# Fewer value copies on ScalarE's queue, and the last second norm ahead of all Gelus

## What was changed

ScalarE's queue carries only the fourth window of each step from step 4 on (12 copies); SyncE's carries the other 52, in order. ScalarE's square, Ln and Exp of the last chunk stand before the first Gelu, and one load of the Gelu table follows them where three loads stood. TensorE's centre and variance of the last chunk stand ahead of the second `hidden`.

```
-        WIN_SP, WIN_ACT = (0, 1), (2, 3)
+        FIRST_SHARED = 4
 ...
-                for j in WIN_SP:
+                for j in range(TPG if u < FIRST_SHARED else TPG - 1):
                     fetch_window(sp_, u, j)
 ...
-                if k in (0, 5):
-                    act.wait_ge(s_vrows[k // 5], 16)
-                for w_ in ((0, 1) if k == 0 else (k + 1,)):
-                    if w_ < NU:
-                        for j in WIN_ACT:
-                            fetch_window(act, w_, j)
+                if k == 5:
+                    act.wait_ge(s_vrows[1], 16)
+                if FIRST_SHARED <= k + 1 < NU:
+                    if k + 1 == FIRST_SHARED:
+                        act.wait_ge(s_vrows[0], 16)
+                    fetch_window(act, k + 1, TPG - 1)
 ...
+            norm_squares(ln[1], 3, CHUNKS[3], bank(7)[:, CHUNK:2 * CHUNK]).then_inc(ln[1]["sq"], 1)
+            norm_scale(ln[1], 3, CHUNKS[3], bank(7)[:, 0:CHUNK])
             act.preload_act_table_set("gelu_and_others")
 ...
             gelu(1, 0)
-            norm_squares(ln[1], 3, CHUNKS[3], bank(7)[:, CHUNK:2 * CHUNK]).then_inc(ln[1]["sq"], 1)
             gelu(1, 1)
-            act.preload_act_table_set("natural_log_exp_and_others")
-            norm_scale(ln[1], 3, CHUNKS[3], bank(7)[:, 0:CHUNK])
-            act.preload_act_table_set("gelu_and_others")
             gelu(2, 0)
             gelu(2, 1)
 ...
             project_out(3, 0)
             project_out(3, 1)
+            centre(3)
+            variance(3)
             hidden(1)
-            centre(3)
             output(0, 0)
-            variance(3)
             output(0, 1)
             output(1, 0)
             output(1, 1)
```

## What the kernel has to compute

```
def _L3_conv_ref(x, ...):
    h = _neighborhood_attention(_layernorm(x, norm1_g, norm1_b), ...)   # 7 x 7 windows, 4 heads
    x = x + h
    y = _layernorm(x, norm2_g, norm2_b)
    y = jax.nn.gelu(y @ fc1_w + fc1_b, approximate=False)
    y = y @ fc2_w + fc2_b
    return x + y
```

## Where the time went without the edit

| what | us |
|---|---|
| time, median of 3 runs (224.0 to 224.9) | 224.56 |
| the profiled execution's own time | 220.94 |
| its span in the profile | 218.8 |
| TensorE busy / VectorE / ScalarE / GpSimd | 188.0 / 150.9 / 116.7 / 60.2 |
| second keys product (TensorE, L1208, from 149.22) | 1.12 |
| last chunk: centre (TensorE, from 208.83) | 0.70 |
| last chunk: square (ScalarE, from 209.56) | 0.38 |
| last chunk: variance (TensorE, from 210.44) | 0.70 |
| last chunk: Ln and Exp (ScalarE, from 211.84) | 0.47 and 0.42 |
| outputs of the first two parts (TensorE, 209.46 to 210.51 and 211.07 to 212.55) | 1.05 and 1.48 |

### Profiler output for the unedited kernel

The page is one execution under the profiler, slowest core; times in us unless marked ns, Lnnn a source line. Parts: engine busy times, 40 slices in busy tenths (PEclk is TensorE's granted clock), DMA queues, the critical chain, the costliest instruction groups (busy, mean ns, idle before and its releaser), DMA issues.

```text
span 218.8 us, 5257 instructions
## 1 busy us (share of the span) xinstructions
PE 188.0 (86%) x2246; PEld 103.6 (47%) x2246; DVE 150.9 (69%) x210; ACT 116.7 (53%) x186; POOL 60.2 (28%) x48
## 2 busy tenths in 40 slices
PE   7999979960996993788998999787989999999983
PEld 6333334320522120223675664264868878787721
DVE  1283999999999999987633416358586776875312
ACT  0455799385380942315202653863566463564983
POOL 2045506235235064100000000006455444644000
PEclk9999999967699998599999999999999999999999
DMA  6910000000000000000000000014333311010002
GB/s 167 394 77 0 0 0 0 3 0 0 0 0 1 1 0 0 0 0 0 3 0 0 0 3 0 0 48 137 95 106 95 104 44 40 25 40 3 3 0 96
DMA packets 9845, 8.13 MB, mean 37 GB/s; under 512 B 864, under 2 KB 8544, under 8 KB 9824
## 3 DMA queue, kind: packets, MB, share of 16 engines
q1 hardware_dynamic: 6304, 6.18, 8.6%
q10 hardware_dynamic: 3520, 1.64, 2.6%
HBM read 6.77 MB, written 1.05 MB: 36 GB/s over the span
## 4 chain that ended last, share of the span: by engine, by line
PE 38%; ACT 11%; DVE 7%; issue 3%; ACTq 2%; DVEq 0%
PE ps L1262 5%; PE ps L925 5%; PE ps L1281 4%; PE ps L1285 4%; PE ps L1299 3%; ACTq L301 2%; PE ps L1247 2%; DVE bt L696 2%; PE ps L1154 2%; PE ps L1171 2%; ACT GC L534 1%; ACT xbuf L573 1%; DVE xc L727 1%; ACT x L504 1%; ACT yb L583 1%
## 5 line engine op out<-in xcount | busy, mean ns | idle before, releaser
L355 POOL TENSOR_TENSOR xbuf<-xbuf,nmx 128x400 f32<-128x400 f32 x32 | 27.0, 854 | 86.4 <-DVE nmx L877 86.4
L1020 PE MATMUL ps<-yb,cs 128*128 128x512 f32 x32 | 26.5, 959 | 14.4 <-POOL yb L347 13.0
L347 POOL TENSOR_TENSOR yb<-xc,GC 128x1024 f32<-128x1024 f32 x7 | 23.8, 3397 | 38.6 <-DVE xc L709 38.6
L425 ACT ACTIVATE dA<-dd,Adb,An 128x1024 f32<-128x1024 f32 x8 | 13.9, 1737 | 19.2 <-DVE dd L684 11.9
L1020 PEld LDWEIGHTS ps<-yb,cs 128*128 128x128 f32 x32 | 7.2, 248 | 31.8 <-POOL yb L347 19.2
L696 DVE SCALAR_TENSOR_TENSOR bt<-dd,we,GC 128x1024 f32<-128x1024 f32 x8 | 21.3, 2664 | 0.1
L925 PE MATMUL ps<-cs 128*128 128x128 f32 (+1 forms) x56 | 17.9, 430 | 0.0
L877 DVE TENSOR_REDUCE nmx<-xbuf 128x4 f32<-128x400 f32 x32 | 17.7, 558 | 0.0
L1262 PE MATMUL ps<-cs,xbuf 128*100 128x128 f32 x128 | 17.4, 278 | 0.1
L868 DVE TENSOR_TENSOR xbuf<-ps,bias 128x400 f32<-128x400 f32 x32 | 16.8, 565 | 0.9 <-PE ps L1247 0.8
L573 ACT ACTIVATE xbuf<-ps 100x512 f32<-100x512 f32 x32 | 17.2, 590 | 0.2
(11 more groups left out here) (202 smaller groups left out, 337.8 us busy)
## 6 DMA issues: line engine op xcount, KB each, us to landing
xbuf<-xrows SPq DMA_DIRECT2D x4, 272.0 KB, 7.0
GC<-vrows ACTq DMA_DIRECT2D x16, 50.0 KB
GC<-vrows SPq DMA_DIRECT2D x16, 50.0 KB
ud<-vrows SPq DMA_DIRECT2D x16, 50.0 KB
ud<-vrows ACTq DMA_DIRECT2D x16, 50.0 KB
bias<-rpbx SPq DMA_DIRECT2D x1, 600.0 KB, 8.8
wl<-wlate SPq DMA_DIRECT2D x1, 566.5 KB, 7.0
cs<-consts SPq DMA_DIRECT2D x1, 538.0 KB, 7.8
```

The costliest lines, as they stand in the source:

```text
L347: pool.tensor_tensor(perm(yb[:, g % 2, :], False, False), perm(xc[:, g % 2, :], False, False), perm(Cs[:, i, :], jp == 1, False), ALU.mult ...
L355: pool.tensor_tensor(s3, s3, nmx[:, n % 4, :].unsqueeze(2).to_broadcast([P, TPG, NK]), ALU.add).then_inc(s_sub, 1)
L1020: last = mm(bank(2 * jp + hf), w("ident"), yv[:, rows[hf], :], start=False, stop=(g % ND == ND - 1), skip_group_check=True)
```

## Timing with the edit

The kernel now needs 3.2% more time.

| | before | after |
|---|---|---|
| time, median of 6 runs | 224.16 us (220.34 to 224.9) | 228.87 us (226.42 to 231.66) |
| ratio of comparable runs | | 1.0322, 95% interval 1.0196 to 1.0447 |
| profiled execution, its span | 220.94, 218.8 us | 231.66, 228.5 us |
| first values product to the steady stretch | 142.32 to 166.59: 24.27 us | 145.37 to 170.36: 24.99 us |
| last residual to third Gelus (starts) | 208.07 to 214.14: 6.07 us | 211.86 to 223.90: 12.04 us |

The changed kernel is slower, by 3.2% and by 2.0 to 4.5% by the interval. Both kernels show a faster and a slower state, and the ratio compares the executions in the faster one alone, two before (220.34 and 221.64 us, mean 220.99) and four after (226.42 to 229.32 us, mean 228.10), while the profiled execution after is a slower one.

A forecast was written before the change was run, and what follows sets the result against it. TensorE was taken never to stop between attention's start and the tail, so a shift at the start reaches the tail whole. Sum: 224.56 - 0.3 (start) + 4.2 (tail order) + 0.3 (clock), about 228.7 us, range 226.8 to 230.8.

The forecast's parts named there:

- The order of the tail: Tail behind attention's last chunk: first Gelus wait for the whole second norm, third Gelu 3.4 to 4.6 us later; 4.2 summed.
- Two loads removed: Tail: two of three table loads go, 1.28 us each; counted in full (2.6 us) only in the case for about 220.6 us.
- The clock behind the gap: Tail: TensorE idles some 4.4 us, and a lower granted clock after it may add up to 1 us; 0.3 summed.
- The start of attention: Attention's first steps: keys up to 1.45 us earlier, SyncE's four windows per step barely in time; 0.3 us gained.

## Afterwards

### Why the prediction had the direction and most of the price, and where it was too small

The main cause is the new order of the tail: the first Gelus wait for the last chunk's whole norm, which costs 4.23 us by itself, and TensorE stands idle for 4.4 us meanwhile, which costs 1.2 to 1.7 us more through its lower clock behind the gap. With the tail's order changed alone the kernel took 227.14 us, ratio 1.0294 (1.0192 to 1.0397); with the copies moved alone 224.63 us, ratio 1.0014 (0.9927 to 1.0101). The prediction said slower, by 4.1 us to 228.7, and at most 230.8. The ratio of comparable runs, 1.0322, puts the changed kernel at 224.56 x 1.0322 = 231.8 us, 7.2 us slower, and the traces of before and after add 6.7 us in the two changed stages. That the median of 228.87 us lies beside the forecast is luck: two terms of the sum were too small, both in the same direction. Its terms, one by one:

- **The order of the tail: right.** It was said that the first Gelus, which had run while TensorE projected, would wait for the whole norm, and that the outputs of the first two parts would no longer fit under a wait: 3.4 to 4.6 us, taken as 4.2. With TensorE kept busy in the gap, so that its clock stayed at 1.00, the tail from the last residual to the third Gelus took 10.30 us against 6.07 before: 4.23 us. In that trace the chain is norm 3.38, load 1.31, first Gelus 2.17, second hidden product to third 2.66, third hidden product 0.78, hand-overs included; the forecast was a little short on the norm, 3.2 us, as it took centre and variance at 0.65 us each where the rows have 0.70. Before, the first Gelus had ended at 208.13, 0.06 us after the residual started.
- **Two loads removed: no gain behind the residual.** Two of three loads went, and the prediction left one in the new chain. Of the two, the one at 212.78 had run to 214.06 beside the third hidden product, which ended at 214.11; only the one at 210.54 had lain on the path. The load that stayed had run at 204.72, while TensorE projected, and now stands behind the norm, from 215.25. So one load lies between the last residual and the third Gelus in either kernel. The change saves 2.56 us of ScalarE's time and still costs 4.23 us of the path, as the batch of Gelus cannot start before the slowest of its inputs. The Trainium skill, page "ScalarE: Activation LUTs", section "Table sets: the hidden batching unit", has the rule behind such a change: batch activation calls by set. The same page of the Trainium skill, section "What ACT_TABLE_LOAD costs", gives 1283 ns for the load and about 2.66 us for a switch with a drain. The traces agree with the first (1.28 us) and not with the second: from the end of Exp at 215.23 to the start of Gelu at 216.54 the whole switch took 1.31 us, and that is what holds here.
- **The clock behind the gap: mis-sized, and the step that failed most.** The prediction saw the gap of 4.4 us and the lower clock, allowed up to 1 us and put 0.3 into the sum. The gap was 4.4 us, the granted clock fell inside it and stood at 0.50 from 218.70 to 222.60; the second hidden product took 1.24 us and not 0.71, the stretch from it to the third 3.89 us and not 2.66, and the third up to its Gelus 1.30 us and not 0.78. That is 1.75 us by these rows, and 1.74 us against the run that kept TensorE busy in the gap with spare products. In two other kernels with the same gap the price was 1.5 and 1.2 us, so even the least lies above the 1 us allowed.
- **The start of attention: the wrong sign.** A gain of 0.3 us was forecast, from keys that come up to 1.45 us earlier. The keys did start right behind their product, 0.04 us after its end, but the first weighing of the values came only 0.14 us earlier within the stage, and the stage took 24.99 us against 24.27. In the two other traces with the same copies, with the old tail and with spare products in the gap, it took 25.17 and 24.84 us, and with the copies as before and the tail's order changed 24.87, of which 0.52 is a halt that the profile does not explain. So the traces show no gain and a loss of about 0.6 to 0.9 us against 24.27; the kernel's time with the copies moved alone cannot tell it from nothing. It had been said that four copies of 0.79 us fit just into a step of 3.2 us, so that the windows land barely in time; they land late. The second weighing started 0.99 us after the last exponential that it needs, with only the windows of its step left to wait for. With ScalarE taking the fourth window from step 1 on, and not from step 4, the stage took 24.37 us, in one trace.

So 4.2 us for the order came out as 4.23, 0.3 for the clock as 1.74 and a gain of 0.3 at the start as a loss of 0.72 in the traces of before and after: 6.7 us in place of 4.2.

Of the Trainium skill, page "DMA: Bandwidth & Descriptors", the section "Issuing engines are not separate DMA queues" bears on this last point: starting transfers from several engines saves only the time that a sequencer needs to start them. The traces fit that: one issue took 0.75 us (median) on either queue, but 21 in a row on SyncE's took 17.66 us, 0.84 us each, and four of those, 3.4 us, are longer than a step of 3.2 us.

### What to carry to other kernels

The table load that ran beside another engine's product cost nothing here; before loads are merged by pulling work ahead, ask which input of the merged batch comes last and what the batch used to hide. Where a new order opens a gap on TensorE, price the work behind the gap at the lower clock, by rows that show it (here 1.24 us for a product of 0.71), and not as a small allowance; if TensorE has products to spare, filling the gap took 1.2 to 1.7 us off the tail here. A queue that takes over another's transfers has to keep the pace of the steps with its issues alone, or it becomes the new wait.

### What the runs showed that was not expected

The stretch ahead of attention, the same instructions in all six traces, ended near one of two times: the first product of attention's values started at 142.1 to 142.3 us in four of them (before; the tail's order changed alone; spare products in the gap; ScalarE taking the fourth window from step 1 on) and at 145.4 to 145.5 in two (after; the copies moved alone). The granted clock from 98 to 142 us was 1.00 in the four and 0.92 in the two; in these it stood at 0.56 and 0.57 from 114 to 120 us, where TensorE was busy throughout. So 3 us of a single trace's difference can come from a stretch that nobody changed. Why the clock dips there in some executions stays open.

The clock's return differs as well. Behind the same gap of 4.4 us the third hidden product took 1.24 us in the changed kernel, 1.00 us with the tail's order changed alone and 0.71 us with ScalarE taking the fourth window from step 1 on. The tail took 12.04, 11.81 and 11.53 us, that is 1.2 to 1.7 us above the 10.30 us of the kernel that kept TensorE busy in the gap.
